# A selective-scan kernel with earlier first loads, convolutions begun up to two steps ahead, and another order of work on VectorE and ScalarE

## What was changed

- The first loads of `ssm_phase` (first weights, all tokens of the first half, convolution parameters, identity) are issued in `step_phase`, into tiles that live from there on (`Ahead`); the first six weight tiles are split there too. `dat` has another layout in DRAM, so that one load of it reads 4 KB in one piece for each partition, and is stored by eight transfers.
- In `PLAN`, tile 0 of a sequence's convolution goes from the first step of the sequence before it (steps 0 and 4) to the end of the step ahead of that (steps 7 and 3); gate 2 goes from the end of step 7 to the middle of step 0. The parameters `cp` get two buffers, and at the switch of halves the tokens are loaded one step earlier.
- On VectorE the low parts of the output weights and `q_start` stand earlier in their steps; on ScalarE the first extra tile stands ahead of the first mask, the masks ahead of the end tiles, and the convolution's silu last in its step.

```diff
+class Ahead:
+    def __init__(self, nc, S, ctx):
+        def sb(n, s, d=F32):
+            return ctx.enter_context(nc.sbuf_tensor("m_" + n, s, d))
+        self.xn = sb("xn", [P, 2, KD, HT], F32R)
+        self.wx = sb("wx", [P, 2, XBC, KD * P], F32R)
+        self.sacc = sb("sacc", [P, SLOTS, DM])
+        self.cp = sb("cp", [P, 2, XBC, 5])
+        self.eye8 = sb("eye8", [P, HPG, P])
+        self.eye_ld = S("m_eye_ld")
+        self.cp_ld = [S(f"m_cp_ld{i}") for i in range(2)]
+        self.xn_ld = [S(f"m_xn_ld{i}") for i in range(2)]
+        self.first_ld = [S(f"m_first_ld{i}") for i in range(3)]
+        self.w_hi, self.w_lo = S("m_w_hi"), S("m_w_lo")
...
         def _(sp):
+            def load_xn(b):
+                for s in range(4 * b, 4 * b + 4):
+                    sp.dma_start(ahead.xn[:, :, :, s * P:(s + 1) * P].bitcast(F32),
+                                 xnt_dram[s].rearrange("p a (k t) -> p a k t", k=KD)).then_inc(ahead.xn_ld[b], 16)
...
             sp.dma_start(masks[:], S.masks_dram).then_inc(ld, 16)
+            sp.dma_start(ahead.sacc[:, 0:2, :], wx_dram[0, 0:2].rearrange("j p c -> p j c")).then_inc(ahead.first_ld[0], 16)
+            sp.dma_start(ahead.sacc[:, 2:XBC, :], wx_dram[0, 2:XBC].rearrange("j p c -> p j c")).then_inc(ahead.first_ld[1], 16)
+            load_xn(0)
+            for b in range(2):
+                sp.dma_start(ahead.cp[:, b, :, :], cp_dram[0]).then_inc(ahead.cp_ld[b], 16)
+            sp.dma_start(ahead.eye8[:], S.eye8_dram).then_inc(ahead.eye_ld, 16)
+            sp.dma_start(ahead.sacc[:, XBC:, :], wg_dram[0, :, 0:SLOTS - XBC, :]).then_inc(ahead.first_ld[2], 16)
+            load_xn(1)
             sp.wait_ge(dtc, 5)
-            sp.dma_start(dat_dram, dat[:].rearrange("h a t -> h (a t)")).then_inc(out, 16)
+            for g in range(GROUPS):
+                sp.dma_start(dat_dram[g].rearrange("a (h t) -> h a t", h=HPG), dat[g * HPG:(g + 1) * HPG, :, :]).then_inc(out, 16)
             sp.wait_ge(v, 13)
             sp.wait_ge(ac, 10)
             sp.dma_start(par_dram.rearrange("g p a k h -> p g (a k h)"),
                          par[:].rearrange("p g a k h -> p g (a k h)")).then_inc(out, 16)
-            sp.wait_ge(out, 32)
+            sp.wait_ge(out, 16 * (GROUPS + 1))
+        @block.gpsimd
+        def _(pool):
+            pool.wait_ge(v, 11)
+            for j in range(XBC):
+                pool.wait_ge(ahead.w_hi, j + 1)
+                pool.tensor_tensor(ahead.wx[:, 1, j, :], ahead.sacc[:, j, :], ahead.wx[:, 0, j, :].bitcast(F32),
+                                   ALU.subtract).then_inc(ahead.w_lo, 1)
         @block.vector
         def _(dve):
...
             act.activation(an[:], al[:], ACT.Exp).then_inc(ac, 1)
+            for j in range(XBC):
+                act.wait_ge(ahead.first_ld[0 if j < 2 else 1], 16)
+                act.activation(ahead.wx[:, 0, j, :], ahead.sacc[:, j, :], ACT.Copy).then_inc(ahead.w_hi, 1)
             act.wait_ge(v, 11)
...
-        ([("g", 5)], [("g", 6)]), ([("g", 7), ("x", 0)], [("x", 1)]), ([("x", 2), ("x", 3)], [("x", 4)]),
-        ([("x", 5)], [("g", 0)]), ([("g", 1)], [("g", 2)])]
+PLAN = [([("g", 2)], [("x", 1)]), ([("x", 2), ("g", 3)], [("x", 3)]),
+        ([("x", 4), ("x", 5)], [("g", 4)]), ([("g", 5)], [("x", 0), ("g", 6)]),
+        ([("g", 7)], [("x", 1)]), ([("x", 2), ("x", 3)], [("x", 4)]),
+        ([("x", 5)], [("g", 0)]), ([("g", 1)], [("x", 0)])]
 GATES_AHEAD = 3
 X_SPLIT, G_SPLIT = {2: (0, 1), 3: (2, 3), 4: (4, 5)}, {5: (0, 1), 6: (2, 3)}
...
-            return [[w for w in part if not (kind == "last" and (s >= 5 or (s == 4 and w[0] == "x")))] for part in PLAN[s]]
+            if kind == "first":
+                due = [[w for w in part if w[0] == "x" or w[1] >= GATES_AHEAD] for part in PLAN[0]]
+                return [w for part in PLAN[SLOTS - 1] for w in part if w[0] == "x"] + due[0], due[1]
+            return [[w for w in part if not (kind == "last" and s >= (3 if w[0] == "x" else w[1]))] for part in PLAN[s]]
+        def conv_for(q, it, s):
+            b = s // 4
+            return (q + 2, it + 1, b) if s % 4 == 3 else (q + 1, it + b, 1 - b)
         def gates_before(it, s, w):
-            return GU * (it + (1 if s >= 6 else 0)) + w
+            return GU * (it + (1 if s >= w else 0)) + w
...
             def load_dab(hf, g, s):
-                sp.dma_start(dab[:, s % 2, :].rearrange("p (h t) -> p h t", h=HPG),
-                             dat_dram[bass.ds(g * HPG, HPG), bass.ds(hf * HT + s * P, P)].partition_broadcast(P))\
-                    .then_inc(dab_ld[s % 2], 16)
+                sp.dma_start(dab[:, s % 2, :], dat_dram[g, hf * SLOTS + s].partition_broadcast(P)).then_inc(dab_ld[s % 2], 16)
...
             def prologue():
-                sp.dma_start(sacc[:, 0:2, :], wx_dram[0, 0:2].rearrange("j p c -> p j c")).then_inc(first_ld[0], 16)
-                load_xn(0, 0)
-                sp.dma_start(sacc[:, 2:XBC, :], wx_dram[0, 2:XBC].rearrange("j p c -> p j c")).then_inc(first_ld[1], 16)
-                sp.dma_start(cp[:], cp_dram[0]).then_inc(cp_ld, 16)
-                sp.dma_start(eye8[:], S.eye8_dram).then_inc(eye_ld, 16)
-                sp.dma_start(sacc[:, XBC:FIRST, :], wg_dram[0, :, 0:FIRST - XBC, :]).then_inc(first_ld[2], 16)
                 for i in range(FIRST, WP):
                     piece(None, i, wg_dram[0, :, i - XBC, :])
...
...
                         piece(it, i, ow_dram[g, :, i, :])
-                if kind == "switch" and s in (2, 5):
-                    sp.wait_ge(g_done, GU * it + (4 if s == 2 else 8) + 1)
-                    sp.wait_ge(in_done, XBC * (GQ * it + (1 if s == 2 else 2)) + 1)
+                if kind == "switch" and s in (1, 5):
+                    sp.wait_ge(g_done, GU * it + (4 if s == 1 else 8) + 1)
+                    sp.wait_ge(in_done, XBC * (GQ * it + (1 if s == 1 else 2)) + 1)
                     load_xn(hn, s // 4)
                 if kind != "last":
-                    if s == 3:
-                        plain_wait(sp, eye_ld, 16, ctap, 3 * XBC * (q + 2) + 1)
-                        sp.dma_start(cp[:], cp_dram[gn]).then_inc(cp_ld, 16)
+                    if s % 4 == 1:
...
             def prologue():
-                for i in range(WP):
+                for i in range(XBC, WP):
                     low_piece(None, i)
...
                 dve.wait_ge(yi_done, u + 2)
                 dve.tensor_tensor(p_yi[:], p_yi[:], xd[:, r, :], ALU.add).then_inc(y_done, 1)
+                if s == 1:
+                    low_output(it, (2, 3))
                 if c < 3:
...
                 if kind != "first":
                     low_part(u - 1)
-                if s == 1:
-                    low_output(it, (2, 3))
                 if c == 0:
                     if kind != "first":
...
                 for what, j in mid:
                     if what == "x":
-                        conv(q + 1, j, 1 - b)
+                        qx, _, bx = conv_for(q, it, s)
+                        conv(qx, j, bx)
+                if c == 0:
+                    q_start(it, s)
                 dve.wait_ge(rs_done, u + 2)
                 dve.wait_ge(sg_done, u + 2)
                 dve.scalar_tensor_tensor(out=yn[:, r, :], in0=p_yi[:], scalar=rs[:, r:r + 1], in1=sg[:, s % 4, :],
                                          op0=ALU.mult, op1=ALU.mult).then_inc(yn_done, 1)
                 if has_next(s, kind):
                     x_and_m(u + 1, q + (c == 3), it + (s + 1) // SLOTS, (s + 1) % SLOTS)
+                if s == 0:
+                    low_output(it, (0, 1))
                 if kind != "first":
                     dve.wait_ge(sacc_zero, 1 if hf == 0 or s == 0 and kind == "head" else 1 + ((s - 1) % SLOTS + 1))
                     add_out(u - 1, (s - 1) % SLOTS)
-                if s == 0:
-                    low_output(it, (0, 1))
-                if c == 0:
-                    q_start(it, s)
                 for what, j in end:
                     if what == "x":
-                        conv(q + 1, j, 1 - b)
+                        qx, _, bx = conv_for(q, it, s)
+                        conv(qx, j, bx)
...
             def prologue():
-                for i in range(XBC):
-                    high_piece(None, i)
-                act.wait_ge(cp_ld, 16)
+                act.wait_ge(cp_ld[0], 16)
...
                     for what, j in part:
                         if what == "x":
-                            if s == 4:
-                                act.wait_ge(cp_ld, 16 * it + 32)
-                            evac(q + 1, j, 1 - b, u)
+                            qx, ix, bx = conv_for(q, it, s)
+                            if j == 0:
+                                act.wait_ge(cp_ld[bx], 16 * ix + 16)
+                            if c == 3:
+                                evac(qx, j, bx, a_done, u + 2)
+                            else:
+                                evac(qx, j, bx, yi_done, u + 1)
                         else:
```

(99 more changed lines are left out.)

## What the kernel has to compute

```python
proj = jnp.einsum('bld,pd->blp', hidden_states, in_proj_w)     # of the normalised input
gate = proj[..., :I]; hbc = proj[..., I:I + CONV_DIM]; dt = proj[..., -H:]
pad = jnp.pad(hbc, ((0, 0), (K - 1, 0), (0, 0)))
conv = conv_bias
for k in range(K):
    conv = conv + pad[:, k:k + L, :] * conv_weight[:, k]
xBC = jax.nn.silu(conv)                                        # x, B and C
dt_p = jax.nn.softplus(dt + dt_bias)
dA = jnp.exp(dt_p * A); dtx = dt_p[..., None] * x
def step(state, inp):
    state = state * dA_t[..., None, None] + dtx_t[..., None] * B_t[:, :, None, :]
    y_t = jnp.einsum('bhpn,bhn->bhp', state, C_t)
...
y = jnp.moveaxis(ys, 0, 1) + x * D[None, None, :, None]
yn = (yg * lax.rsqrt(var + EPS)).reshape(B, L, I) * norm_weight * jax.nn.silu(gate)
out = jnp.einsum('bli,di->bld', yn, out_proj_w)
# beside it, for the feed-forward weights:
idx = jnp.searchsorted(bounds, flat / absmax); w = NF4_CODE[idx] * absmax
```

## Where the time went without the edit

| | |
|---|---|
| time, median of 3 runs | 2807.58 us (2807.02 to 2808.79) |
| the profiled execution, its own time | 2805.15 us |
| its span in the profile | 2803.3 us |
| TensorE busy (matmuls) | 2558.0 us, 91% |
| VectorE busy | 2010.1 us, 72% |
| GpSimd busy | 1555.9 us, 56% |
| ScalarE busy | 1410.8 us, 50% |
| mean granted TensorE clock | 0.975 |
| DMA | 239.56 MB in 276145 packets, mean 85 GB/s |

### One profiled run, no edit

One profiled execution on the slowest core, in us unless ns is written; L12 is line 12 of the kernel. 1 busy time (PEld: TensorE's weight loads), 2 busy tenths in 40 slices (PEclk: granted clock), 3 DMA queues, 4 the chain that ended last, 5 costly groups with the idle time before them and its releaser, 6 DMA issues. The chain is left out here.

```text
span 2803.3 us, 42139 instructions
## 1 busy us (share of the span) xinstructions
PE 2558.0 (91%) x12392; PEld 2037.3 (73%) x12392; DVE 2010.1 (72%) x2639; ACT 1410.8 (50%) x2379; POOL 1555.9 (56%) x1279
## 2 busy tenths in 40 slices
PE   6479999999999999999999999999978999999997
PEld 5257777777777777777777777777756888877775
DVE  5468888888888887888888888888863354454433
ACT  2246666666666666666666666566652221231211
POOL 1137786777877777687787878777660000140000
PEclk9889999999999999999999999999998999999999
DMA  5443433344353446444333333534215313332311
GB/s 183 130 94 76 82 77 81 66 84 75 67 81 81 84 68 144 93 69 80 81 84 67 74 78 65 97 68 82 64 47 160 106 56 106 99 99 90 90 39 54
DMA packets 276145, 239.56 MB, mean 85 GB/s; under 512 B 24592, under 2 KB 215184, under 8 KB 275872
## 3 DMA queue, kind: packets, MB, share of 16 engines
q1 hardware_dynamic: 274352, 232.97, 37.3%
q0 software_dynamic: 1712, 5.56, 0.7%
HBM read 196.67 MB, written 41.81 MB: 85 GB/s over the span
## 5 line engine op out<-in xcount | busy, mean ns | idle before, releaser
L652 POOL TENSOR_TENSOR m_q_acc<-m_q_acc,m_q_mask 128x576 f32<-128x576 f32 x448 | 654.0, 1460 | 376.1 <-ACT m_q_mask L910 332.1
L60 PE MATMUL m_p_in<-m_xn,m_wx 128*128 128x512 f32 x2304 | 565.9, 397 | 43.6 <-DMA m_xn<-xnt 23.2
L60 PEld LDWEIGHTS m_p_in<-m_xn,m_wx 128*128 128x128 f32 x2304 | 428.9, 190 | 139.7 <-DVE m_cv L705 23.6
L705 DVE SCALAR_TENSOR_TENSOR m_cv<-m_p_in,m_cp,m_cv 128x511 f32<-128x511 f32 (+2 forms) x576 | 426.2, 744 | 47.5 <-ACT m_cv L872 33.7
L60 PE MATMUL m_p_ou<-m_ow,m_yt 128*128 128x512 f32 x1536 | 402.7, 412 | 28.1 <-DVE m_ow L778 21.3
L60 PE MATMUL m_p_gate<-m_wg,m_xn 128*128 128x512 f32 x1536 | 377.4, 395 | 0.7 <-ACT m_sg L884 0.7
L905 ACT ACTIVATE m_q_mask<-m_q_w 128x576 f32<-128x576 f32 x448 | 303.1, 677 | 140.0 <-POOL m_q_acc L652 86.7
L60 PEld LDWEIGHTS m_p_ou<-m_ow,m_yt 128*128 128x128 f32 x1536 | 289.3, 195 | 92.6 <-DVE m_ow L778 21.0
L714 DVE TENSOR_TENSOR_SCAN m_dec<-m_dab,m_eye 128x1024 f32<-128x1024 f32 x128 | 340.6, 2661 | 0.2 <-DMA m_dab<-dat 0.2
L1064 PEld LDWEIGHTS m_p_yi<-m_dtx,m_dec 128*128 128x128 f32 x2048 | 245.6, 193 | 122.3 <-DVE m_dec L730 77.8
L60 PEld LDWEIGHTS m_p_gate<-m_wg,m_xn 128*128 128x128 f32 x1536 | 286.3, 189 | 60.2 <-ACT m_sg L884 1.1
(11 more groups left out here) (193 smaller groups left out, 3812.7 us busy)
## 6 DMA issues: line engine op xcount, KB each, us to landing
m_dab<-dat SPq DMA_DIRECT2D x128, 512.0 KB, 14.6
m_raw<-in_wx_dram SPq DMA_DIRECT2D x90, 256.0 KB, 5.9
m_raw<-in_ow_dram SPq DMA_DIRECT2D x64, 256.5 KB, 8.2
t_xn<-xnt SPq DMA_DIRECT2D x32, 512.0 KB, 6.4
m_raw<-in_wg_dram SPq DMA_DIRECT2D x62, 256.0 KB, 3.7
m_q_w<-in_w_dram SPq DMA_DIRECT2D x32, 288.0 KB, 6.9
dq<-m_q_res SPq DMA_DIRECT2D x32, 288.0 KB, 6.2
xnt<-n_xh SPq DMA_DIRECT2D x16, 512.0 KB, 2.9
```

The costliest lines, as they stand in the source:

```text
L60: last = pe.matmul(out, stat(a, k), mov(b, k), start=(n == 0), stop=(n == 3 * kt - 1))
L652: pool.tensor_tensor(q_acc[:], q_acc[:], q_mask[:, j % 2, :, :], ALU.subtract).then_inc(q_add, 1)
L705: dve.scalar_tensor_tensor(out=cv[:, b, j, d:SEQ], in0=p_in[j % 2][:, 0:SEQ - d], scalar=cp[:, j, 3 - d:4 - d], in1=cv[:, b, j, d:SEQ], op ...
```

## Measured

Faster: a run takes 2.6% less time than it did.

The changed kernel takes 2737.05 us (median of 4 runs, 2720.73 to 2741.47) and the kernel before 2808.18 us; the ratio is 0.9735, 95% interval 0.9695 to 0.9776.

A forecast was written before the change was run, and what follows sets the result against it. TensorE was taken as the bound, so only its idle time could fall: 2807.6 us less 26 at the layer's start and 40 in the steady state gives 2742 us, range 2708 to 2780.

The forecast's parts named there:

- The bound: From 300 to 2000 us TensorE is busy 1605.5 of 1700 us, VectorE 1462.6; only TensorE's idle time can fall.
- The start: Start of the layer: loads issued during the step-size phase remove TensorE's waits for tokens, some 26 us together.
- the first wait: Start of the layer: first input products wait for tokens until 119.5 us; about 8 us of this should go.
- the wait for the second half of the tokens: Start of the layer: the first in-step product waits 13.6 us for these tokens; all of it should go.
- the low clock after it: Start of the layer: TensorE starts at the lower clock after the second wait for tokens, counted as about 4 us more.
- The steady part: Steady state: TensorE waits about 104 us in four kinds; two fifths, about 40 us, expected back.
- the even spread of the taps in `PLAN`: Steady state, VectorE: steps 0 and 4 lose one tile of three taps, steps 3 and 7 gain one.
- the waits ahead of the turning: Steady state: 27.2 us of TensorE waits named issue, ahead of a turning that also needs VectorE's work.
- the term for the order of work: Steady state: said only that output weights are ready earlier (TensorE waits 21.3 us for the low ones); no separate size.
- The taps of step 5: Steady state: step 5 keeps its three tiles, so TensorE's waits for taps, 19.2 us, stay.
- The wait for the decay product: Steady state: TensorE waits 36.6 us for this product, the largest of the four kinds; VectorE is named.
- the rival that was named: Tile 0's taps ending steps 3 and 7 delay VectorE: 1.4 us in about 30 places, some 2825 us; slower 0.04.

## Looking back

### Why the prediction was right in its sum, and what it left out

**The bound: right.** The forecast said that TensorE bounds the kernel and that only its idle time can be won. Its busy time is 2558.0 us before and 2559.0 us after; the idle time fell.

**The start: right in size, the cause shared.** 26 us were expected from the early loads, as 8 from the first wait, 14 from the wait for the second half of the tokens and 4 from the low clock after it. The first step came 25.5 us earlier, and the kernel with the early loads and nothing of the new plan or orders took 2777.6 us beside 2805.0, 27.5 us less. The early issue is not the whole cause: the new layout of `dat` alone, with no early load, brings 14 us, 8 of them at the start. Its loads, 512 KB each, land in 3.7 and not 14.6 us, and with them the wait for the second half of the tokens falls from 13.6 to 1.4 us; in the kernel before, three of them stand ahead of those tokens in the queue. What the early issue would give without the new layout, no run shows. The Trainium skill, page "DMA: Bandwidth & Descriptors", section Specifications, gives 512 B as the smallest transfer for line rate; by that alone the old pieces of 512 B would have done as well as those of 4 KB. Here they took four times as long, and the measurement decides.

**The steady part: the size right (40 forecast, 40.5 measured), but not by the sum that was made.** The forecast laid the gain to the even spread of the taps in `PLAN`, and saw the order of work as a helper for the output weights. Each was run without the other. In the table, an iteration is one group of heads, and the low clock is 1.2 GHz for TensorE.

| on top of the early loads | time, us | 15 iterations, us | TensorE idle in them | at the low clock |
|---|---|---|---|---|
| nothing | 2777.6 | 1813.0 | 95.3 | 44.4 |
| new plan | 2733.5 | 1768.5 | 66.2 | 27.3 |
| new orders on VectorE and ScalarE | 2712.0 | 1742.4 | 34.1 | 54.6 |
| both (the changed kernel) | 2737.1 | 1764.8 | 48.3 | 75.1 |

The plan alone does what was forecast: 44.0 us, most of it from the waits ahead of the turning (18.8 to 3.8 us) and for the taps (19.2 to 9.6 us). The step that failed is the term for the order of work. It had none of its own beyond the output weights, and it is worth more than the plan (65.5 us alone); and the two draw on the same idle time, so that the plan costs 25 us under the new orders. A gain that was not foreseen and a loss that was not foreseen nearly cancel, and that the sum still came out at 2742 beside 2737 is luck in that part.

**The main cause of the measured outcome** is twofold. The early loads with the new layout give 27.5 of the 71 us. The rest (40.5 us; the kernel before took 2805.0 us beside these runs and 2808.2 beside the changed kernel, hence the 3 us that are missing) is idle time of TensorE, which either the new plan or the new orders would have won alone: with the orders put back the kernel takes 2733.5 us, as much as with them, and with the plan put back 2712.0 us. Within the orders ScalarE's carries the gain: added to VectorE's new order it brings 58.1 us (2770.2 to 2712.0), while VectorE's by itself brings 7.4 us (2777.6 to 2770.2), which the intervals of the ratios do not clear of the noise. ScalarE's order with nothing new on VectorE but the start of the rounding gives 2703.1 us, the lowest time of all.

**How ScalarE's order acts** was read from traces. With ScalarE's masks ahead of the end tile GpSimd gets them sooner: its waiting for them falls from 285 to 103 us in 1600 us. Its subtractions then no longer run ahead of VectorE's scan as step 1 begins. With the old orders the scan there takes 3.52 us and the low output weights 2.55 us, with the new one 2.28 and 1.41 us, and the scan of step 5 falls from 3.42 to 2.28 us; that of step 3 grows from 2.67 to 3.10 us. Over the 15 iterations VectorE's busy time falls by 42.8 us (1561.1 to 1518.3), and the iterations by 77.6 us (1813.0 to 1735.4). The Trainium skill, page "SBUF — State Buffer", section "Who interferes with whom", says that a VectorE instruction with two SBUF inputs contends with a GpSimd instruction that reads SBUF, that the shared ports are an exclusive lock, and that the order of issue decides who blocks. The traces agree: with the old orders a subtraction ends at 532.94 us and the scan, begun at 531.57 us, takes 1.2 us longer than alone; with ScalarE's order the scan begins first and keeps its 2.28 us, and the two subtractions behind it take 4.59 us and not 2.8. That the collisions make the gain is argued, not shown, and two runs speak against their being the whole of it. A run in which the scan of step 1 was freed (3.32 to 2.28 us) and that of step 5 was not stayed at 2773.6 us beside 2770.2. And the new plan alone won its 44 us with the scan of step 1 as long as before (3.52 us). Nor was it tested which part of ScalarE's order counts, the masks ahead of the end tile or the silu at the end of the step.

**The waits that were to stay.** The taps of step 5 were to be waited for as before (19.2 us): wrong. The wait is gone, and it is gone too with VectorE's new order alone; the new plan alone halves it. The wait for the decay product, the largest in the forecast, stayed (35.4 to 33.6 us over the 15 iterations).

**What the forecast had not: the entry to step 1.** In the new plan step 0 has no tile of taps between the scan and the start of the rounding. The two rounding operations now run beside GpSimd's `xw` and `xd` and take 1.53 and 1.19 us, not 0.75 and 0.46, ahead of the product that TensorE waits for; the low output weights behind it take 2.54 us, and 1.50 us under the same orders with the old plan. The wait for the product is no longer than with the old plan (32.1 and 31.7 us); new beside it is a wait of 1.0 us for the sum, which the old plan has only where VectorE's order is new and ScalarE's old. The changed kernel, VectorE in step 0:

```profile
505.64 1.53 DVE L802 TENSOR_TENSOR m_q_w<-m_q_w,m_q_inv 128x576 f32<-128x576 f32 x1
507.21 1.19 DVE L804 TENSOR_SCALAR m_q_acc<-m_q_w 128x576 f32<-128x576 f32 x1
...
510.70 2.54 DVE L816 SCALAR_TENSOR_TENSOR m_ow<-m_raw,m_ow 128x512 fp32r<-128x512 f32 x2
513.17 0.67 DVE L809 TENSOR_TENSOR m_sacc<-m_sacc,m_p_ou 128x512 f32<-128x512 f32 x1
```

From about the second wait on the granted clock falls to half in every iteration, for 75.1 us in 15 iterations. With the rounding's start moved behind the product the kernel took 17 us less (2720.0, with intervals of the two ratios that overlap at their edge). In the profiled executions TensorE's idle time is no smaller (175.0 and 181.0 us) while its busy time is (2559.0 and 2536.8 us), with 27.3 us of low clock in the 15 iterations. The runs of the changed kernel go the same way: 2720.7 us at a mean clock of 0.978, and 2735.8 to 2741.5 us at 0.970 to 0.972. The fall of the clock was in no term of the sum; the rival that was named, new waits of 1.4 us after the taps of steps 3 and 7, did not come.

### What to carry to other kernels

When one engine waits for a second by a microsecond here and there, look at what a third engine does beside the second: the order of work on ScalarE, which TensorE hardly waited for, was worth 58 us, and that on VectorE, which it did wait for, some 7 us. Two improvements that draw on the same idle time don't add: run each alone and both, since here the new orders are 25 us faster without the new plan. A broadcast load that is waited for is best laid out in DRAM so that each partition reads one long piece; in the steady part, where nobody waited for it, the layout gave next to nothing.

### What the runs showed of the hardware

- A load of 512 KB, spread to 128 partitions, lands in 14.6 us in pieces of 512 B and in 3.7 us in pieces of 4 KB (medians of 128 loads).
- VectorE's scan of 128x1024 takes 2.28 us alone and up to 3.52 us beside GpSimd. GpSimd's work is stretched as well, the smallest most of all: its operation on 128x1 values takes 0.19 us at the median and up to 2.24 us, as here in the changed kernel (engine, duration in ns, least, median and most):

```profile
L719 POOL TENSOR_SCALAR m_ve<-m_ss x128: 190/192/2242, 149.9 to 2016.2; 128x1 f32<-128x1 f32 x128
```

- The granted clock of TensorE can fall to 1.2 GHz in a kernel in which it is busy 94% of the time. With waits of 1.32 and 1.00 us close together in each iteration it was low for 3.4 or 6.8 us in every one (75.1 us in 15 iterations); with one wait of 2.38 us in their place, seven times in all (27.3 us). The number of waits does not decide it alone: with one wait of 1.51 us an iteration another kernel had 54.6 us. The price shows in TensorE's busy time for the same 15 iterations: 1716.5 us with 75.1 us at the low clock, 1699.0 us with 27.3 us.
